# Pacing the last twelve mask loads of a two-layer graph attention kernel

## The diff under test

Loads 116 to 127 wait for one thing more: load n - 2 must have landed. All twelve are issued in the slot of job n - 3, behind the power of that slot. Before, they were issued in the slot of job n - 4; the loads 122 to 125 behind its power, the others ahead of it. What is loaded, and to where, stays the same, and no other engine's program is touched.

```diff
+PACED = 116
@@ load(n)
+                if n >= PACED:
+
+                    pool.wait_ge(*load_sem(n - 2))
                 semaphore, _ = load_sem(n)
@@ for s in SLOTS:
                 n = s + AHEAD - 1
-                if KEPT + EARLY + AHEAD <= n < min(SPARE_PLACES) or JOBS - 2 <= n < JOBS:
+                if KEPT + EARLY + AHEAD <= n < PACED:
                     load(n)
                 for third in range(3):
                     if (q := due(VAR, s, third)) is not None:
                         invert(MB + q)
-                if min(SPARE_PLACES) <= n < JOBS - 2:
-                    load(n)
+                if PACED <= n - 1 < JOBS:
+                    load(n - 1)
```

## The program it belongs to

```python
def layer(x):
    h = jnp.maximum(_layernorm(x), 0.0)
    Wh = h @ W
    e = leaky_relu((Wh @ a1)[:, None] + (Wh @ a2)[None, :], 0.2)
    scores = jnp.where(adj > 0, e, NEG_INF)
    attention = softmax(scores, axis=1)
    return x + elu(attention @ Wh)
```

## Where the time went without the edit

| what | value |
|---|---|
| median of 3 runs | 854.06 us (853.06 to 856.65) |
| span of the profiled execution, slowest core (core 7) | 848.9 us; the time of this execution by itself is not listed |
| spans of the 8 cores | 842.7 to 848.9 us |
| TensorE, VectorE, ScalarE, GpSimd busy | 76%, 80%, 85%, 12% |
| mask loads (q0) | 67.12 MB written, 94.9% of 16 DMA engines |

### Profiler output for the unedited kernel

One profiled execution on the slowest core, in us unless ns is written; L12 is line 12 of the kernel. 1 busy time (PEld: TensorE's weight loads), 2 busy tenths in 40 slices (PEclk: granted clock), 3 DMA queues, 4 the chain that ended last, 5 costly groups with the idle time before them and its releaser, 6 DMA issues. The chain is left out here.

```text
span 848.9 us, 22049 instructions; the slowest of 8 cores (842.7 to 848.9 us)
## 1 busy us (share of the span) xinstructions
PE 645.9 (76%) x9606; PEld 627.2 (74%) x9606; DVE 680.7 (80%) x918; ACT 722.0 (85%) x853; POOL 104.1 (12%) x171
## 2 busy tenths in 40 slices
PE   0579877785998589885877859875896758778894
PEld 0478877784988589885877849875896758778894
DVE  2589878967898788967889589977798677979876
ACT  0499999879787979879998999879997599889864
POOL 4331000100101010110101001010010100020102
PEclk9999999998999989998999879999999889989997
DMA  9999999999999999999999999999999999999900
GB/s 144 84 86 86 86 86 87 86 88 84 79 85 86 88 85 86 87 87 86 85 86 86 87 86 86 86 87 85 86 88 85 85 86 87 86 86 88 84 8 16
DMA packets 19253, 71.04 MB, mean 84 GB/s; under 512 B 2128, under 2 KB 2512, under 8 KB 19024
## 3 DMA queue, kind: packets, MB, share of 16 engines
q0 software_dynamic: 18432, 67.12, 94.9%
q1 hardware_dynamic: 576, 2.36, 1.1%
q10 hardware_dynamic: 144, 0.10, 0.0%
HBM read 270.63 MB, written 0.26 MB: 319 GB/s over the span
## 5 line engine op out<-in xcount | busy, mean ns | idle before, releaser
L901 PE MATMUL acc<-G,a 128*128 128x130 f16 x7776 | 519.2, 229 | 109.5 <-DVE a L1218 105.7
L901 PEld LDWEIGHTS acc<-G,a 128*128 128x128 fp8e4 x7776 | 499.9, 102 | 120.2 <-DVE a L1218 107.2
L639 ACT ACTIVATE a<-srow,bigd 128x1024 uint8<-128x1024 f32 x448 | 475.2, 1137 | 24.8 <-PE acc L901 24.6
L1210 DVE TENSOR_TENSOR a<-ring,a 128x1024 uint32<-128x1024 uint32 x98 | 119.8, 1222 | 90.2 <-ACT a L639 73.9
L473 POOL DMA_DIRECT2D ring<-adj x105 | 56.7, 540 | 610.8 <-DVE a L1218 600.6
L1200 DVE TENSOR_TENSOR entries<-entries,ring 128x1024 uint32<-128x1024 uint32 x99 | 120.7, 1219 | 0.0
L1218 DVE TENSOR_TENSOR a<-ring,a 128x1024 uint32<-128x1024 uint32 x98 | 119.5, 1219 | 0.0
L947 PE MATMUL S<-late 128*128 128x130 f16 x384 | 50.3, 220 | 20.1 <-issue 20.1
L674 ACT ACTIVATE late<-srow,bigd 128x1024 uint8<-128x1024 f32 x56 | 59.5, 1135 | 0.0
L947 PEld LDWEIGHTS S<-late 128*128 128x128 fp8e4 x384 | 37.7, 98 | 21.2 <-issue 21.2
L947 PE MATMUL S<-late,kept 128*128 128x130 f16 x384 | 50.5, 222 | 0.0
(11 more groups left out here) (191 smaller groups left out, 661.5 us busy)
## 6 DMA issues: line engine op xcount, KB each, us to landing
ring<-adj POOLq DMA_DIRECT2D x105, 512.0 KB, 23.0
kept<-adj POOLq DMA_DIRECT2D x18, 512.0 KB, 53.2
late<-adj POOLq DMA_DIRECT2D x5, 512.0 KB, 92.9
xs<-x SPq DMA_DIRECT2D x1, 1792.0 KB, 15.4
xs<-x SPq DMA_DIRECT2D x1, 256.0 KB, 3.4
out<-ex SPq DMA_DIRECT2D x2, 128.0 KB, 2.7
wp<-weights ACTq DMA_DIRECT2D x1, 98.0 KB, 3.6
```

Of the source, the lines that this page charges most:

```text
L639: r = nc.scalar.activation(to[:, b], srow_of(0, g)[:, 0:rows], ACT.Relu, bias=bigd[0][:, blocks * l + b:blocks * l + b + 1], scale=BIG)
L901: r = nc.tensor.matmul(chunk(g, k), tile[:, n, b * P:(b + 1) * P].bitcast(FP8), G0[:, near_blocks * l + n, c].rearrange("p t e -> p (t e)" ...
L1210: tts(u32(to), u32(tile), u32(to), ALU.bitwise_and).then_inc(a1_ready, 1)
```

## A guess before measuring

It took the loads as the tightest stream, with the last landing set by the slowest DMA engine. From 854.06 us, minus 1 to 3 for an earlier landing, plus 0 to 2 for load 125, it forecast 853.0 us, range 848.5 to 858.0.

## On the chip

New time over old: 1.0031, so close to no change.

The changed kernel takes 856.55 us (median of 20 runs, 852.87 to 858.95), the kernel before 853.53 us (20 runs, 850.16 to 856.93). The ratio is 1.0031, with a 95% interval of 1.0019 to 1.0044: a small loss, some 2.6 us by the ratio and 3.0 us by the medians, where a gain of about 1 us was forecast. The profiled execution took 856.26 us, of which core 7, the slowest, has a span of 854.5 us (before 848.9).

A forecast was written before the change was run, and what follows sets the result against it.

The forecast's parts named there:

- The likeliest direction: Whole kernel: slightly faster, at 853.0 us; faster by over 0.5% had a chance of 0.22, slower by over 0.5% 0.18.
- within 0.5%: Whole kernel: the case that the time changes by no more than 0.5% either way, chance 0.60.
- the slowest engine still holds the load between: Paced loads: 6.0 us of work on the slowest DMA engine covers a 0.59 us issue and the start-up, leaving no gap.
- The sum: End of kernel: 854.06 us, minus 1 to 3 for an earlier last landing, plus 0 to 2 for load 125's later issue.
- load 125 is the tightest place: Load 125, behind the power ending near 793.96 us: some 1.5 us left for start-up, 0 to 2 us lost if insufficient.
- the faster engines are held back and the slowest gains a part of the 5 to 9 us: DMA engines: faster ones wait for the slowest, which, where they share a limit, gains part of its 5 to 9 us lag.
- little of a change in the landings can reach the end: Last two stages: TensorE is busy 9.1 and 9.55 us of 10, so at most some 1 to 3 us reaches the end.
- The strongest other way: Twelve paced loads: start-up exceeds the 6.0 us cover, about 0.7 us gap each, tail 8 us later, 862 us; no separate chance.

## Afterwards

### Why the prediction was wrong

**What the loss is.** The kernel became 0.31% slower (ratio 1.0031, 1.0019 to 1.0044) because loads are now issued behind a power, and the one that matters is, by the landings, load 118 behind GpSimd's power of group 6 (a computation for the second layer). That power waits for VectorE's statistics. In the kernel before, load 118 went out at 733.33 us on the profiled core, 15.10 us ahead of the power; in the changed kernel it went out at 752.62, 2.0 us before the last engine was through with load 117 (754.7) and less than that before the others. With the twelve loads moved ahead of the power and the new wait kept, the time was that of the kernel before (ratio 1.0001, 0.9983 to 1.0018); with the wait removed and the loads left behind the power, the ratio was still 1.0022 (1.0003 to 1.0041). The interval of the change and that of the wait with the loads ahead just don't overlap (1.0019 and 1.0018). Without the wait the times don't resolve what the order is worth (1.0022 behind the power, 1.0007, 0.9991 to 1.0024, ahead of it), nor do they resolve whether the wait adds to the loads behind the power (1.0031 against 1.0022). The landings say the same as the first pair: with the wait in both, the end came 139.2 us after load 110's landing with the loads ahead, 141.3 with them behind, as means over the 8 cores. That it is load 118 and not load 125 was not tried by itself. It is read from the landings: the order costs 2.5 us from load 115 to load 121 (40.2 against 37.7), where 118 lies, and nothing from 121 to 127 (37.1 against 37.6), where 125 lies. The packets show the gap at load 118: with the change, on five of the 8 cores no packet of any load ran on any of the 16 engines for 0.40 to 1.12 us around the end of load 117. With the same wait and the loads ahead of the power there is no such moment on any core from load 110 to load 127, and in the kernel before none on any core near load 117. Only 0.7 us of the 2.5 stand at load 118 itself. The other 1.8 us stand at the loads 119 to 121, each issued 5.3 us or more before the last engine was through with the load ahead of it; there the packets were slower: those that started from 760 to 770 us took 824 to 880 ns as means of the cores, against 763 to 823 with the loads ahead of the power and 769 to 787 in the kernel before. Why they were slower stays open.

**The likeliest direction, slightly faster at 853.0 us: missed.** The measured 856.55 us lies inside the range of 848.5 to 858.0, and the change of 0.31% in the "within 0.5%" that had the chance of 0.60. But the centre stood on the other side of the kernel before, and the small size of the loss is no merit of the account that led there.

**That the slowest engine still holds the load between, 6.0 us of work, so that its stream stays gapless: this step failed.** The sum had 0 to 2 us for load 125 and nothing for load 118, whose new place behind the power of group 6 it left out. The step was right only where the wait for the landing two places ahead was the last thing that held the issue. Load 118's wait had been met at 748.3 us, and the power held it another 4.3 us. The issue then came 2.0 us ahead of the end of load 117, within the 1.2 to 2.7 us that a load was later seen to need from its issue to its first packet. The distance of the last landings of loads 117 and 118 grew from 6.2 to 7.5 us as a mean of the cores. Over the whole stretch, load 115 to load 127, the last engine's pace went from 72.7 us (6.06 per load) to 77.3 us (6.44 per load).

**That load 125 is the tightest place: wrong place.** The prediction looked at the power of group 7 alone. Two powers are in the stretch, and the change put a load behind each. The one of group 6 moved a load that had been 15.10 us ahead of it. Load 125's 0 to 2 us can't be seen in the landings.

**That the faster engines are held back and the slowest gains a part of the 5 to 9 us by which it ends behind them: it gained nothing.** The faster engines ran dry, as expected, and DMA fell from 85 to 52 GB/s between 735 and 745 us. After that all 16 worked on the same load and finished it within 0.7 to 2.8 us of each other on every core, but the stretch that followed was no faster. The stage of the kernel before and of the changed kernel, in this order:

```profile
765.00:775.00 10.00, 8.44 (x142) 8.08 (x140) 9.96 (x11) 10.00 (x13) 1.39 (x3) 1.00 1.02 88
```

```profile
765.00:775.00 10.00, 7.82 (x128) 7.47 (x128) 9.97 (x10) 10.00 (x16) 0.54 (x1) 1.00 1.03 80
```

The share was 1.03 at 80 GB/s, before 1.02 at 88. All engines busy and fewer bytes moved means that each packet took longer. Why they do is not settled; from 800 to 810 us there were 86 GB/s again. The idle time of the faster engines by itself was cheap: with the loads ahead of the power the same stage fell to 66 GB/s, and the ratio was 1.0001.

**That little of a change in the landings can reach the end, since TensorE is busy 9.1 and 9.55 us of 10: this step failed as well.** The end followed the last landing in every kernel measured: on every core of eight kernels the span ended 33.1 to 35.8 us after load 127 had landed, even where that landing came 31 us later. TensorE's busy time was no sign of a limit; with one load in flight, the landings from load 115 to load 127 stretched by 35.5 us and the time by 35 us. The kernel before had 34.4 us as a mean, against 33.3 to 34.0 in the six others with two or more loads in flight, so it had at most about 1 us of slack.

**The strongest other way, a gap of 0.7 us on each of twelve loads and 862 us: right in kind, too large.** With two loads in flight and none behind a power, the stretch from load 115 to load 127 took 75.3 us (37.7 + 37.6) against 72.7, about 0.2 us per load, and none of it showed in the time beyond its interval. The start-up that no row had isolated, measured with one load in flight, is 1.2 to 2.7 us from issue to first packet; the step per load is then 3.0 us over the 6.06 of before. Two loads of 6 us cover that.

### What to carry to other kernels

Where a load stream sets the end, as here, don't put its issues in program order behind an instruction that waits for computed data without asking what that wait costs; look at the last thing that held each issue, for every such instruction in the stretch and not only for the tightest by one's own arithmetic. Whether a stretch is bound by its loads is read from the distance between the last landing and the end over the cores: if it is constant, as here within 33.1 to 35.8 us, a later landing is a later end, however busy the engines look. A mean DMA share hides which engine counts: here the idle time of the engines that ran ahead was cheap (66 GB/s in one stage at a ratio of 1.0001), and a late issue for the last one was not.

### What the hardware showed that was not expected

The 16 engines of one core drift apart by themselves: in the kernel before the last one finished load 20 4.1 us after the first, and load 115 9.5 us after it (means of the cores). One drained queue brought them within 2.8 us of each other up to the end on every core (1.9 us as a mean at load 127 with the change).

A 4096-byte packet of a load took 625 ns when only one or two engines were still at work at the end of the kernel before, and 780 ns on average with all 16 at work. Between 760 and 770 us, behind the drained queue, it took 824 to 880 ns on the eight cores of the changed kernel, as the mean of a core, and between 800 and 810 us 784 to 805 again. The drained queue is not a full account of this: with the new slots, no wait and the loads ahead of the power, the first engine stayed at least 4.9 us ahead of the last in every load, and yet the packets of the same stretch took 810 to 873 ns. The shorter packets of a nearly idle core fit a limit that the engines share. The Trainium skill, in DMA: Bandwidth & Descriptors, section "Specifications", gives an HBM limit of about 358 GB/s per core, as half of what a stack gives; the profile's 319 GB/s read over the span, and 2 MB in 6.06 us, 346 GB/s, agree with such a limit. What the slow packets come from stays open.
